# Key rows by token taken from the copied keys by transposes, values projected for two groups at once

### Which function is being tuned?

```python
def attn(x, Wq, Wk, Wv, Wo):          # 16 heads of 32, x is (16, 512, 128)
    q, k, v = heads(x @ Wq), heads(x @ Wk), heads(x @ Wv)
    def step(carry, qkv):             # over 512 tokens, GAMMA = 0.99
        S_K, C_QV, G = carry
        C_prev = GAMMA * C_QV
        G = GAMMA * G + outer(k_t, k_t @ C_prev)
        S_K = GAMMA * S_K + outer(k_t, k_t)
        C_QV = C_prev + outer(q_t, v_t)
        return (S_K, C_QV, G), q_t @ (S_K @ C_QV - G)
    return merge(scan(step, zeros, (q, k, v))) @ Wo

def ffn(x):                           # 128 -> 512 -> 512 -> 512 -> 128, ternary weights with scales
    h = silu(tlin(x, w1)) * tlin(x, w2)
    return tlin(gelu(tlin(gelu(tlin(h, h1)), h2)), w3)

x = x + layernorm(attn(layernorm(x)))
x = x + layernorm(ffn(layernorm(x)))
```

### Which lines change?

The `kv` step per group is replaced by two steps per pair of groups: `kx` transposes the copied keys `kt` of two groups (four 128x128 blocks) into one PSUM bank, and `v` projects the values of two groups. Each is copied to `kkv` by one ScalarE instruction over 512 columns. The second arrangement of the key weights is no longer loaded or split, so three pieces of 256 KB precede the feed-forward weights in place of four, and the first loads come in another order. In the first unit both value projections wait until slot 1. The diff, cut to its core:

```diff
...
 LN1, XT, PROJ = -9, -8, -7
 WO, LN2A, LN2B, XT2, GU, H1, H2, W3, LN3 = 11, 12, 13, 14, 15, 17, 20, 22, 23
 LAG = 3
+NPAIR = NG // 2
+FIRST_PROJ = (0, 0, 0, 2, 1, 1, 2, 2)
 FIRST_SLOT, BRANCH_SLOT, END_SLOT = -3, GU - 1, (U - 1) * ITEMS + LN3 + 1
 
 MOVED = {0: {H1: 20, H1 + 1: 21, H2: 22, H2 + 1: 23, W3: 29, LN3: 30},
...
         if off in (LN1, XT):
             return off - LN1 + FIRST_SLOT
         if PROJ <= off < PROJ + 2 * NG:
-            return FIRST_SLOT + 2 + max(0, (off - PROJ) // 2 - 1)
+            return FIRST_SLOT + 2 + FIRST_PROJ[off - PROJ]
     if u == 1 and off in (LN1, XT, PROJ):
         off += 1
     return u * ITEMS + MOVED.get(u, {}).get(off, off)
...
         steps = [(kind, n, off) for kind, last in (("wo", WO), ("xt2", XT2)) for n, off in parts(u, last)]
         steps += [("h1", n, H1 + n) for n in range(2)] + [("h2", n, H2 + n) for n in range(2)]
         steps += [("w3", 0, W3), ("xt", 0, XT)]
-        for g in range(NG):
-            steps += [("qk", g, PROJ + 2 * g), ("kv", g, PROJ + 2 * g + 1)]
+        for p in range(NPAIR):
+            steps += [("qk", 2 * p, PROJ + 4 * p), ("qk", 2 * p + 1, PROJ + 4 * p + 1), ("kx", p, PROJ + 4 * p + 2), ("v", p, PROJ + 4 * p + 3)]
         steps = [(kind, n, start_of(u, off)) for kind, n, off in steps] + [("gu", m, start_of(u, GU) + GU_STEPS[u][m]) for m in range(NM)]
         out += [(u, kind, n) for kind, n, at in steps if at == slot]
-    return sorted(out, key=lambda f: f[1] == "xt" or f[1] == "xt2" and f[0] < U - 1)
+    return sorted(out, key=lambda f: (f[1] == "xt" or f[1] == "xt2" and f[0] < U - 1, f[0:2] == (0, "v")))
 
 
 F_BANKS, A_BANK, X_BANK, OT_BANK = 2, 2, 6, 7
 TAIL_BANKS = {(U - 1, "gu", m): A_BANK + m for m in range(NM)} | {(U - 1, "h1", 0): 6, (U - 1, "h1", 1): 7, (U - 1, "h2", 0): 2, (U - 1, "h2", 1): 3}
-TAIL_BANKS |= {(U - 1, "w3", 0): 4, (U - 1, "wo", 1): 5, (U - 1, "xt2", 1): X_BANK, (U - 3, "w3", 0): OT_BANK}
+TAIL_BANKS |= {(U - 1, "w3", 0): 4, (U - 1, "wo", 1): 5, (U - 1, "xt2", 1): X_BANK, (U - 3, "w3", 0): OT_BANK, (0, "kx", 0): X_BANK}
 
 
 def placed():
...
             "xt": lambda u, n: [(s_xlo, u + 1)],
             "xt2": lambda u, n: [(s_x2lo, u + n + 1)],
             "qk": lambda u, n: [(s_qs, NG * u + n + 1)],
-            "kv": lambda u, n: [(s_kvc, NG * u + n + 1)],
+            "v": lambda u, n: [(s_vc, NPAIR * u + n + 1)],
+            "kx": lambda u, n: [(s_kxc, NPAIR * u + n + 1)],
             "wo": lambda u, n: [(s_yc, u + n + 1) if n == 0 else (s_ln["ln2a"], LN_STEPS["ln2a"] * (U + 1))],
             "gu": lambda u, n: [(s_h, NM * u + n + 1)],
             "h1": lambda u, n: [(s_g1, NM * u + 2 * n + 2)],
...
 
         W = 512
         spare = kkv[:, 1].rearrange("p g c k d -> p (g c k d)")
-        stages = [spare[:, i * W:(i + 1) * W] for i in range(4)]
+        stages = [spare[:, i * W:(i + 1) * W] for i in range(3)]
         stages += [flat(gel2[:])[:, i * W:(i + 1) * W] for i in range(2)] + [flat(pre[:])[:, i * W:(i + 1) * W] for i in range(2)]
         stages += [oe[:, 1].rearrange("p c g d -> p (c g d)")[:, i * W:(i + 1) * W] for i in range(2)]
         stages += [x2[:, 2 * i:2 * i + 2].rearrange("p u c d -> p (u c d)") for i in range(2)] + [flat(silu[:]), outt[:].rearrange("p u c d -> p (u c d)")]
-        pieces = [(w, pair, i) for i in range(2) for w, pair in ((w_qk, wqk), (w_kv, wkv))] + [(w_1, w1, 0), (w_2, w2, 0)]
+        pieces = [(w_qk, wqk, 0), (w_qk, wqk, 1), (w_value, wvalue, 0), (w_1, w1, 0), (w_2, w2, 0)]
         pieces += [(w, pair, k) for w, pair in ((h_1, wh1), (h_2, wh2)) for k in range(NM)]
         raw = [(src[:, k * W:(k + 1) * W], stage, [y[:, k * W:(k + 1) * W] for y in pair])
                for (src, pair, k), stage in zip(pieces, stages)]
         assert len(raw) == len(stages)
-        NRAW, NPROJ = len(raw), 4
+        NRAW, NPROJ = len(raw), 3
         OE_STAGED, X2_STAGED = NPROJ + 6, NPROJ + 8
         s_raw = [sem(f"raw_weights{n}_loaded") for n in range(NRAW)]
 
...
             sp.dma_start(x_all[:, 0], x[:, 0]).then_inc(s_x0, 16)
             sp.dma_start(raw[0][1], raw[0][0]).then_inc(s_raw[0], 16)
             sp.dma_start(ident, tables[:, 0:P]).then_inc(s_ident, 16)
-            sp.dma_start(raw[1][1], raw[1][0]).then_inc(s_raw[1], 16)
             sp.dma_start(table[:, P:FIRST_TABLES], tables[:, P:FIRST_TABLES]).then_inc(s_table, 16)
+            for n in (1, 2):
+                sp.dma_start(raw[n][1], raw[n][0]).then_inc(s_raw[n], 16)
             sp.dma_start(x_all[:, 1], x[:, 1]).then_inc(s_x1, 16)
-            for n in (2, 3):
-                sp.dma_start(raw[n][1], raw[n][0]).then_inc(s_raw[n], 16)
             sp.dma_start(table[:, FIRST_TABLES:], tables[:, FIRST_TABLES:]).then_inc(s_table2, 16)
             for slot in range(2, 11):
                 if slot >= 4:
...
                 b = u % 2
                 if c == 0 and n >= 1:
                     pe.wait_ge(s_oc, n)
+                if cu == 0:
+                    pe.wait_ge(s_vc, NPAIR * u + g // 2 + 1)
                 pe.wait_ge(s_wt, n + 1)
                 for h in range(4):
                     m = mm(ot_v[beside(h), 2 * P:3 * P], kkv[:, b, g, cu, 2, rows(h)], wt[:, n % 2, h, :],
...
                         keep_warm(WARM_XT)
                 elif kind == "qk":
                     if u == 0:
-                        pe.wait_ge(s_split, 1 if n < 2 else 3)
+                        pe.wait_ge(s_split, n // 2 + 1)
                     pe.wait_ge(s_xlo, u + 1)
                     for r in range(2):
                         m = three(f_2[f][:, r, :], part_of(wqk, (2 * n + r) * P, (2 * n + r + 1) * P), (xt[0][:], xt[1][:]))
                     m.then_inc(s_qk, 1)
-                elif kind == "kv":
+                elif kind == "v":
                     if u == 0:
-                        pe.wait_ge(s_split, 2 if n < 2 else 4)
+                        pe.wait_ge(s_split, 3)
                     pe.wait_ge(s_xlo, u + 1)
                     for c in range(NCU):
-                        m = three(f_2[f][:, c, :], part_of(xt, c * P, (c + 1) * P), part_of(wkv, 2 * P * n, 2 * P * (n + 1)))
-                    m.then_inc(s_kv, 1)
+                        m = three(f_2[f][:, c, :], part_of(xt, c * P, (c + 1) * P), part_of(wvalue, 2 * P * n, 2 * P * (n + 1)))
+                    m.then_inc(s_v, 1)
+                elif kind == "kx":
+                    pe.wait_ge(s_kt, NG * u + 2 * n + 2)
+                    for g in range(2):
+                        for c in range(NCU):
+                            m = nc.tensor.transpose(f_2[f][:, g, cols(c)], kt[:, u % 2, 2 * n + g, cols(c)], ident)
+                    m.then_inc(s_kx, 1)
                 elif kind == "wo":
                     if u == 0:
                         pe.wait_ge(s_wo, 16)
...
                 if kind == "xt":
                     act.wait_ge(s_xt, u + 1)
                     if u:
-                        act.wait_ge(s_kv, NG * u)
+                        act.wait_ge(s_qk, NG * u)
+                        act.wait_ge(s_v, NPAIR * u)
                         act.wait_ge(s_xlo, u)
                     fn(xt[0][:], ps_f[f][:, 0:TU], ACT.Copy).then_inc(s_xhi, 1)
                 elif kind == "xt2":
...
                     if u >= 2:
                         act.wait_ge(s_a, ITEMS * (u - 2) + NG + n + 1)
                     fn(kt[:, u % 2, n], f_2[f][:, 1, :], ACT.Copy).then_inc(s_kt, 1)
-                elif kind == "kv":
-                    act.wait_ge(s_kv, NG * u + n + 1)
+                elif kind == "v":
+                    act.wait_ge(s_v, NPAIR * u + n + 1)
                     if u >= 2:
-                        act.wait_ge(s_o, ITEMS * (u - 2) + NG + n + 1)
+                        act.wait_ge(s_o, ITEMS * (u - 2) + NG + 2 * n + 2)
                     elif u == 1 and n == 0:
                         act.wait_ge(s_split, NPROJ)
-                    v = f_2[f].rearrange("p c (k d) -> p c k d", k=2)
-                    fn(kkv[:, u % 2, n, :, 1:3, :], v, ACT.Copy).then_inc(s_kvc, 1)
+                    fn(kkv[:, u % 2, 2 * n:2 * n + 2, :, 2, :], f_2[f].rearrange("p c (g d) -> p g c d", g=2), ACT.Copy).then_inc(s_vc, 1)
+                elif kind == "kx":
+                    act.wait_ge(s_kx, NPAIR * u + n + 1)
+                    if u >= 2:
+                        act.wait_ge(s_pd, ITEMS * (u - 2) + NG + 2 * n + 2)
+                    elif u == 1 and n == 0:
+                        act.wait_ge(s_split, NPROJ)
+                    fn(kkv[:, u % 2, 2 * n:2 * n + 2, :, 1, :], f_2[f].rearrange("p g (c d) -> p g c d", c=NCU), ACT.Copy).then_inc(s_kxc, 1)
                 elif kind == "wo" and n == 0:
                     act.wait_ge(s_y, u + 1)
                     if u == 0:
...
                     if f == (U - 2, "h1", 0):
                         continue
                     fill(*f)
-                    if f == (0, "xt", 0):
-                        high_half(1)
```

(44 more changed lines are left out.)

### What does the profiler show before the change?

The page is one execution under the profiler, slowest core; times in us unless marked ns, Lnnn a source line. Parts: engine busy times, 40 slices in busy tenths (PEclk is TensorE's granted clock), DMA queues, the critical chain, the costliest instruction groups (busy, mean ns, idle before and its releaser), DMA issues.

```text
span 189.0 us, 8421 instructions; the slowest of 8 cores (185.7 to 189.0 us)
## 1 busy us (share of the span) xinstructions
PE 174.9 (93%) x3604; PEld 150.2 (79%) x3604; DVE 132.7 (70%) x416; ACT 103.7 (55%) x260; POOL 37.0 (20%) x72
## 2 busy tenths in 40 slices
PE   7869999999999999999999999999999997889970
PEld 2457888888888778789988898898888866789960
DVE  2555667898768998887788236873999179886553
ACT  2443467577774645455665556548513655688430
POOL 0013111143332421401220203210231011101010
PEclk9996999999999999999999999999999999999996
DMA  5780241332000100000000000000000000000000
GB/s 110 129 279 13 75 150 62 112 92 86 9 17 29 30 3 7 2 3 3 5 5 0 3 3 3 3 5 3 3 3 30 3 3 0 3 0 2 31 31 31
DMA packets 4839, 6.55 MB, mean 35 GB/s; under 512 B 576, under 2 KB 2752, under 8 KB 4800
## 3 DMA queue, kind: packets, MB, share of 16 engines
q1 hardware_dynamic: 4800, 5.98, 11.5%
HBM read 5.45 MB, written 0.52 MB: 32 GB/s over the span
## 4 chain that ended last, share of the span: by engine, by line
PE 73%; DVE 11%; issue 5%; DMA 5%; ACT 2%; SPq 1%; POOL 1%; POOLq 0%; DVEq 0%
PE ps L308 11%; PE ps L309 10%; PE ps L354 9%; PE ps L414 7%; PE ps L402 7%; PE ps L307 6%; PE ps L341 6%; DMA kkv<-w_qk 5%; PE ps L382 4%; PE ps L462 4%; PE ps L373 2%; PE ps L389 2%; PE ps L358 1%; PE ps L324 1%; PE ps L325 1%
## 5 line engine op out<-in xcount | busy, mean ns | idle before, releaser
L863 POOL TENSOR_TENSOR root<-ve,minus_half 128x2 f32<-128x2 f32 (+1 forms) x18 | 12.2, 680 | 70.0 <-DVE ve L704 40.3
L809 DVE TENSOR_TENSOR pm<-ps,table 128x512 f32<-128x512 f32 x32 | 22.0, 687 | 2.4 <-PE ps L414 1.7
L799 DVE TENSOR_TENSOR pds<-pds,table 128x128 f32<-128x128 f32 x32 | 9.3, 291 | 20.4 <-ACT pds L622 20.2
L816 DVE TENSOR_TENSOR wt<-ps,table 128x512 f32<-128x512 f32 x32 | 21.8, 681 | 0.0
L354 PE MATMUL ps<-pm,kkv 128*32 128x128 f32 x512 | 21.1, 283 | 0.4 <-DVE pm L809 0.4
L622 ACT ACTIVATE pds<-ps 128x320 f32<-128x320 f32 (+1 forms) x32 | 13.5, 420 | 12.0 <-PE ps L358 6.0
L884 POOL TENSOR_TENSOR kkv<-kkv,table 128x256 f32<-128x256 f32 x16 | 10.6, 661 | 44.9 <-ACT kkv L559 43.1
L559 ACT ACTIVATE kkv<-ps 128x512 f32<-128x512 f32 x16 | 9.6, 598 | 15.0 <-PE ps L309 15.0
L354 PEld LDWEIGHTS ps<-pm,kkv 128*32 128x32 f32 x512 | 12.2, 110 | 6.7 <-issue 5.8
L308 PE MATMUL ps<-hid_lo,wh_hi 128*128 128x256 f32 x64 | 15.6, 286 | 1.3 <-DVE pre L756 0.7
L402 PE MATMUL ps<-qs,kt 32*128 32x128 f32 x256 | 16.3, 325 | 0.0
(11 more groups left out here) (126 smaller groups left out, 502.6 us busy)
## 6 DMA issues: line engine op xcount, KB each, us to landing
kkv<-w_qk SPq DMA_DIRECT2D x2, 256.0 KB, 6.4
kkv<-w_kv SPq DMA_DIRECT2D x2, 256.0 KB, 7.5
gel<-w SPq DMA_DIRECT2D x2, 256.0 KB, 9.1
pre<-h SPq DMA_DIRECT2D x2, 256.0 KB, 2.6
oe<-h SPq DMA_DIRECT2D x2, 256.0 KB, 3.1
x<-h SPq DMA_DIRECT2D x2, 256.0 KB, 2.8
out<-outt SPq DMA_DIRECT2D x4, 128.0 KB, 1.9
table<-tables SPq DMA_DIRECT2D x1, 384.0 KB, 9.7
```

The lines of the kernel that those rows point to most:

```text
L809: tt(pm[:, n % 2], a_v, lower, ALU.mult).then_inc(s_m, 1)
L816: tt(wt[:, n % 2], w_v, lower, ALU.mult).then_inc(s_wt, 1)
L863: tt(root[:, i, cs], ve[:, i, cs], minus_half[:, cs], ALU.pow).then_inc(s_root[name], 1)
```

### How fast was the old version?

| what | value |
|---|---|
| median time | 190.43 us |
| the profiled execution's own time | 190.84 us |
| its span (slowest core; the cores 185.7 to 189.0) | 189.0 us |
| TensorE busy | 174.9 us, 93%, 3604 matmuls and as many weight loads |
| VectorE, ScalarE, GpSimd busy | 132.7, 103.7, 37.0 us |
| chain that ended last | PE 73%, DVE 11%, issue 5%, DMA 5% |
| granted TensorE clock of the cores | 0.983 to 0.995 |
| copies `kkv<-ps` (L559), ScalarE | 16, 598 ns each |
| copies `kt<-ps` (L551), ScalarE | 16, 384 ns each |
| key scaling `kkv<-kkv,table` (L884), GpSimd | 16, 661 ns each |

### What did the forecast say?

TensorE was taken to bound the kernel from 21 us, loads and VectorE before that. Later units 1.5 us plus start 0.9 us gave 2.4 us less, 188.0 us, range 186.6 to 189.6.

### What happened to the run time?

Change in run time: +2.0%.

The kernel after takes 194.15 us (median of 4 runs, lowest 192.77; the disturbed run of the four is left out of the comparison), against 190.24 us for the kernel before beside it: ratio 1.0199, 95% interval 1.0145 to 1.0254. By this ratio it is slower by 2%, 3.8 us. The prediction was 188.0 us.

What follows compares the result with a forecast made beforehand.

Steps and rivals of the forecast that it cites:

- Later units: Units 1 to 3, six pairs where TensorE bounds: cheaper fills save about 0.25 us a pair, 1.5 us in all.
- Start: Before 21 us, where loads and VectorE bound: the second item's state products start about 0.9 us earlier than before.
- The 21.44 us: Start of the second item's state products in the kernel before, the time the 0.9 us gain was taken from.
- the forecast start of about 20.5 us: Second item's state products, about 0.9 us earlier than 21.44 us, behind a second mask ending near 20.5 us.
- the first scores, put at 10.5 us: Unit 0: scores of the first item near 10.5 us, with the second query and key weights split near 10 us.
- the norm was forecast at 18.6 us: VectorE, unit 1's normalising: slips from 15.94 us before to about 18.6 us, behind mask, two splits and two query scalings.
- the mask was forecast to end at 20.5 us: VectorE, mask of the second item: ends near 20.5 us, because unit 1's norm is done before it.
- The clock: Lowered clock before 21 us: where the new wait for the second mask puts it is uncertain by about a microsecond.
- The strongest way to slower: Late VectorE in slot 0, TensorE idle over 3 us, slot 2 at half clock, transposes stalling their slots: 191.3 us.
- A chance of 0.05 for slower: Whole kernel: chance 0.05 of slower, beside 0.87 for faster and 0.08 for within 0.3%.

### Why was the prediction wrong?

The kernel was forecast at 188.0 us, faster by 2.4; it took 194.15, slower by 3.8. The main cause is one call on VectorE: the moments of the second unit's first norm now stand behind the first unit's query scalings and the split of the value weights, so the norm and, behind it in the same queue, the mask of the second item of attention come late, and TensorE runs dry. With that call put back earlier and the whole rest of the change kept, the kernel took 189.81 us, 0.9979 of the time before, where the change as made has 1.0199. On the median core the second item's state products started at 19.17 us before, at 21.83 us in the kernel after, and at 19.60 us with that one call put back.

- **Later units: about 1.5 us saved by four transposes and six matmuls in place of twelve matmuls per pair of groups.** Right in kind and nearly in size. From the fourth to the last scores the median core took 117.44 us, not 118.79: 1.35 us less. With the new fills in units 1 to 3 alone the kernel before took 189.57 us, ratio 0.9944, about 1.1 us less. In one slot a part was seen to be lost again: the shorter fill only bares a wait of 0.16 us for VectorE's mask.
- **Start: the second item's state products 0.9 us earlier than before.** This is the step that failed, mostly through the time of before that it was compared with. The 21.44 us came from the slowest core, where the second query and key weights landed late (TensorE waited 1.87 us) and which alone of the eight had a lowered clock between 14 and 20 us (0.73 and 0.70). On the median core the same products started at 19.17 us, 2.3 us earlier, so the forecast start of about 20.5 us was already a loss there. Measured on the median core of the kernel after they started at 21.83 us: 2.7 us late, and not 0.9 us early. The other 1.3 us of the miss lie mostly in the first scores, put at 10.5 us, which came at 11.46 us on the median core. The order of work on VectorE was read nearly rightly: on core 0, where the first scores came at 10.56 us, the norm was forecast at 18.6 us and began at 19.06, and the mask was forecast to end at 20.5 us and ended at 20.78. The measured times hold two things that the forecast did not name: 0.81 us of waiting for the inverse root on GpSimd, and 0.8 us by which two steps behind it were stretched. So other steps must have been put too long, and that this part came so near is partly luck. From the first to the third scores the median core lost 3.77 us, of which an earlier first start gives back 0.84.
- **The clock: moved by "about a microsecond", direction open.** It had no term in the sum, and it was a cost. In the kernel before one core had its clock lowered, after a gap of 1.87 us; the kernel after has a gap of 2.16 and 0.50 us (core 0) that costs all eight theirs, at 0.50 to 0.66 of the full clock (the lower level is 1.2 GHz of 2.4) between 23 and 26 us. Slot 2 took 5.26 us in place of 3.74. With nine matmuls of zeros in the gap, the clock was 1.00 on all eight cores from 20 to 26 us, slot 2 took 3.71 us and the kernel 192.15 us, ratio 1.0123: the lowered clock cost about 1.5 us, or 0.8% of the time. The Trainium skill, page "TensorE: Matmul & The Clock Gate", section "What's actually happening", says that the throttled state is the default and that activity releases it; these runs agree, as the only thing added in that kernel was activity.
- **The strongest way to slower: VectorE's run in slot 0 comes late, TensorE idles over 3 us and runs slot 2 at half clock, 191.3 us.** This is what happened, idle for about 2.7 us on core 0 (2.16 + 0.50); its time was 2.9 us short. It too started from the slowest core of before, whose products came 2.3 us later than on the median core, and that is the likely reason, though it is not shown. A chance of 0.05 for slower was far too small for a way that had been spelled out so closely.

The parts add up by the ratios: making the norm late costs 1.0123 - 0.9979 = 1.4% (2.7 us), the clock after it 0.8% (1.4 us), and the rest of the change by itself is 0.2% to the good, within what can be measured. Each difference has an uncertainty of 0.7 to 0.8 per cent, so the first is clear of noise and the second is not by itself; that the clock costs something rests on slot 2, 5.26 us with the lowered clock and 3.71 us without. The reverse also holds: with the moments put late in the kernel before, and nothing else changed, it took 192.12 us, ratio 1.0099.

What stays open: with the moments early, slots 0 and 1 still take 9.33 us on the median core, against 7.30 before, partly offset by the earlier first scores (10.98 us in its profiled execution and 11.46 in that of the kernel after, not 12.30). The trace shows TensorE waiting 0.83 us for the second mask there (core 4). Before that, in every kernel with the new order, TensorE waits 1.60 us on all eight cores for the second split of query and key weights, which stands behind the first mask. On core 0 of the kernel after:

```profile
11.81 0.76 DVE L795 TENSOR_TENSOR wqk_lo<-kkv,wqk_hi 128x512 fp32r<-128x512 f32 x1
...
12.66 0.36 PE L310 MATMUL ps<-xt_hi,wqk_lo 128*128 128x256 f32 x1 [1.60 <-issue]
```

After that wait two of the eight cores of the kernel after, and three with the moments early, had a lowered clock between 14 and 17 us (0.50 to 0.61), which the slowest core pays in full. Moving that split as well was not tried. Nor was the kernel with the new fills in units 1 to 3 alone taken further: at ratio 0.9944 (interval 0.9903 to 0.9986) it is the only one of these whose interval lies wholly below the kernel before.

### What carries over to other kernels?

When work is reordered on an engine that runs in order, look at what stood in its idle time before: a short step whose result another engine must answer (here moments, then an inverse root on GpSimd) should be issued early, or its round trip lands in the open. Take the time of an event before the change from all cores, not from the slowest: the slowest may be slow for a reason of its own, such as weights that landed late or a lowered clock, and a gain measured against it is not there on the others. And a new gap on TensorE is to be priced twice, once for itself and once for the clock behind it.

### What was not expected of the hardware?

VectorE's tiny steps of the norm took 0.56 and 0.54 us in the kernel after, where the same steps took 0.16 us before: they overlapped two GpSimd products, about 0.6 us each, that ran from 17.63 to 18.81 us, and the next one, begun at 18.86 us, took 0.16 us again. With the moments early the steps themselves ran free (0.16 us), but there the norm's last step and the product behind it met GpSimd's work and were stretched:

```profile
16.47 1.02 DVE L740 TENSOR_SCALAR xn<-x_all,mv,rstd 128x128 f32<-128x128 f32 x2
16.79 1.19 POOL L899 TENSOR_TENSOR kkv<-kkv,table 128x256 f32<-128x256 f32 x2 [2.48 <-ACT kkv L577]
17.41 0.72 DVE L815 TENSOR_TENSOR pds<-pds,table 128x128 f32<-128x128 f32 x1
```

They take 0.60 and 0.28 or 0.29 us otherwise. The Trainium skill, page "SBUF — State Buffer", section "Who interferes with whom", describes a pair of SBUF ports that VectorE and GpSimd share as an exclusive lock, also for VectorE operations with both inputs in SBUF. The trace agrees for the two-column steps and for the product `pds`, whose two inputs lie in SBUF: each two-column step lasted 0.56 or 0.54 us, about as long as the GpSimd product beside it, so what it lost, 0.4 us, has nothing to do with its own size.

The same gap did not cost every core its clock: in the kernel after all eight cores waited the same 1.60 us before the second query and key projections, with the same instructions behind it, and between 14 and 17 us two of them were granted 0.50 and six 1.00.
